# Audio tower with routed experts: tile tables from five, six and eight groups, padding rows between tile loads, shorter VectorE work for norms and logits

## The chip, the cores and the metric

One Trainium2 chip, one of its cores. The metric is the device time of one execution in microseconds (us); a smaller number is better. The kernel before takes 940.53 us, the median of three runs (939.90 to 941.44).

## What is computed

`x` holds 64 sequences of 125 steps with 64 features. A convolution over 5 steps gives 121 tokens of 128 channels per sequence, 7744 tokens in all. Then, in float32:

```python
h = _L0_tok_ref(x, L0_tok_W, L0_tok_b, L0_tok_gamma, L0_tok_beta)   # conv, relu, batch norm
h = h + _L0_attn_ref(_layernorm(h, axis=-1), ...)   # 8 heads: softmax(q v^T / 4) v, Wo, plus its input
h = h + _L0_ffn_ref(_layernorm(h, axis=-1), ...)    # 16 experts in 4 groups of 4
...
for e in range(E):
    h = jax.nn.silu(xf @ W1[e]) * (xf @ W3[e])
    out = out + tw[:, e:e + 1] * (h @ W2[e])
```

`tw` is the routing weight of a token for an expert. A softmax over the 4 groups and one over the 4 experts of each group are cut to the best one or two, so a token goes to one to four experts, 1.94 on average for these inputs.

## The kernel before

**Stages.** The convolution with batch norm runs until about 62 us. Attention follows, one sequence per step, in a software pipeline of steps n = -6 to 73, in which each engine works on several sequences at different depths (`steps`, `step` on each engine). The experts run as tiles of 512 rows, all of one expert (`tile`). At the end four planes of expert results are summed with the residual.

**A step.** Among VectorE's instructions of a step are: the statistics of a sequence's tokens (L1136, L1153), the residual (L1140), the logits of one sequence, read from PSUM (L1144), the row minima of the attention scores (row_low, L1177), shift1 and rstd1 (L1185, L1187), the two normed activations xn from PSUM (L1190) and xn2 from SBUF (L1195), and the residual's first part (L1201). 1/sigma comes from GpSimd (L743) for two steps at once. SyncE copies each xn2 (60 KB) into `rows`, the token rows that are scattered later (L569), and every eighth step the residual to `out` (L572). xn2 has two buffers, so VectorE waits, before L1195 in step n, until the copy of sequence n - 9 has landed (L1194). That copy was issued in step n - 2.

**Routing.** Eight sequences form a group; there are eight groups. Group g is routed by VectorE in parts 0 to 7 (`route_part`), part 0 at the end of step 8g + 16 and the others in steps 8g + 17 to 8g + 21; the last group's parts come after the last step, with the x_lo of tile 0 (L1448, `x_rest`) between its parts 3 and 4. The routing counts how many rows each expert has so far (`next_row`) and gives each token a row in its expert's region of `routed` in HBM. GpSimd then scatters the rows with 32 indirect DMAs for each group (L770), four in a step up to step 63 and two after that, and the rest behind the last step. `group_marker` (L759) stands before each group's first scatter.

**Tables.** For each tile, two tables say which expert it belongs to and at which row it starts (`tile_e_i`, `tile_row_i`). The first table has 12 tiles that are already full after six groups (`early_tiles`, built in step 62: L1372 to L1391 are 17 small instructions; spread over the partitions by TensorE, read in step 64, converted in `tables_of`). The second (`late_tiles`, after all eight groups) has the rest and is built in VectorE's work on tiles 0 and 1.

**Loads.** All DMAs but GpSimd's are issued in order by SyncE into one queue. After the last step it issues tile 0's weights (1536 KB), waits for the scatters of six groups, and issues tile 0's rows (328 KB) and weights and rows of tiles 1 to 3. Then it writes 16 blocks of padding rows, one behind each expert's last row (328 KB each, L598). Then come the loads of tile 4 and on, each issued when a slot is free (four slots): weights after the last product of tile t - 4, rows after its transposes and row ids. `late` waits for the pads and for the last scatters before tile 12's load.

**Tiles.** TensorE transposes the rows of tile t + 1 in the first of four chunks of tile t (`x_transpose`, L934), and multiplies with high and low halves (L920 to L922). Chunk 2 and later ones need VectorE's product of the chunk two before (L1488). VectorE writes results into `y_rows`: 12 buffers for tiles 0 to 11, of which four are used again in turn from tile 12 on. So VectorE waits in tile t, from 12 on, before L1466, until the results of the buffer's last tile have landed: those of tile t - 12 for tiles 12 to 15, and of tile t - 4 from 16 on. GpSimd writes them with four indirect DMAs a tile (L788) behind a `marker` (L754), in program order after all scatters.

```python
            load_weights(0, 0)
            sp.wait_ge(scattered[0], 16 * SCATTERS * EARLY_GROUPS + 16)
            load_rows(0, 0)
```

## Time and profile before

| what | us |
|---|---|
| median of three runs | 940.53 |
| profiled execution, its own time | 940.12 |
| its span, first to last instruction | 938.3 |
| TensorE matmuls busy | 733.1 (78%) |
| VectorE busy | 743.4 (79%) |
| ScalarE busy | 584.4 (62%) |
| GpSimd busy | 540.2 (58%) |

```profile
## 2 busy tenths in 40 slices
PE   6957888878786878787631799999999999998200
...
DVE  0458998999999999999783688888788888886295
...
POOL 2057655127777767787777777887445454544400
PEclk9978999999899999999855899999999999999655
DMA  8888764448332323232346997768766766663299
```

The span is cut into 40 slices of 23.5 us. Each digit is the busy share of an engine in tenths (9 is 90% or more); PEclk is TensorE's granted clock in tenths of full speed. PE is TensorE, PEld its weight loads, DVE is VectorE, ACT ScalarE, POOL GpSimd, SP SyncE. Attention takes slices 3 to 19, the tiles 21 to 36. Between them, in slices 20 and 21, TensorE has its lowest share before the end.

### The profile page before, as it was taken

The numbers are of one execution on the slowest core, as the hardware profiler recorded it, in microseconds if no ns is written. First come the engines' busy times: TensorE is split into PE (matmuls) and PEld (weight loads), VectorE is DVE, ScalarE is ACT, GpSimd is POOL, SyncE is SP. The second block draws the span as 40 slices with busy tenths as digits, with TensorE's granted clock in tenths as the row PEclk, the third lists the DMA queues.
The fourth block names the chain that finished last, engine by engine and source line by source line (L and its number), as shares of the span: only waits on it lengthen the run. The fifth ranks groups of instructions, "written<-read, shape, count | busy, mean of one in ns | idle before, by whom it ended". The sixth has DMA issues, their size and how long they took to land.

```text
span 938.3 us, 17531 instructions
## 1 busy us (share of the span) xinstructions
PE 733.1 (78%) x4700; PEld 548.7 (58%) x4700; DVE 743.4 (79%) x2151; ACT 584.4 (62%) x1500; POOL 540.2 (58%) x609
## 2 busy tenths in 40 slices
PE   6957888878786878787631799999999999998200
PEld 2315666656665666565521678888788888876200
DVE  0458998999999999999783688888788888886295
ACT  1437999979797989798511356666666666664100
POOL 2057655127777767787777777887445454544400
PEclk9978999999899999999855899999999999999655
DMA  8888764448332323232346997768766766663299
GB/s 217 345 328 316 261 208 185 171 148 282 102 89 63 84 56 87 61 99 65 82 113 235 372 325 253 281 231 355 298 249 213 256 217 247 231 232 107 87 424 366
DMA packets 59448, 195.67 MB, mean 209 GB/s; under 512 B 13236, under 2 KB 30189, under 8 KB 52333
## 3 DMA queue, kind: packets, MB, share of 16 engines
q1 hardware_dynamic: 42268, 164.34, 48.9%
q0 software_dynamic: 17104, 30.44, 10.6%
q8 instruction: 34, 0.56, 0.2%
q14 instruction: 42, 0.34, 0.1%
HBM read 109.73 MB, written 80.98 MB: 203 GB/s over the span
## 4 chain that ended last, share of the span: by engine, by line
PE 40%; POOL 17%; DVE 14%; issue 10%; DMA 8%; ACT 6%; SPq 3%; DVEq 0%; POOLq 0%; ACTq 0%
POOL routed L770 14%; DMA resid<-planes 4%; PE scores_ps L920 3%; PE scores_ps L921 3%; PE scores_ps L922 3%; PE pt_ps L921 3%; PE pt_ps L922 3%; PE pt_ps L920 3%; DVE row_low L1177 3%; PE proj_ps L813 2%; ACT probs L1021 2%; PE dve_ps L813 2%; PE act_ps L934 2%; PE dve_ps L950 2%; PE o_ps L922 2%
## 5 line engine op out<-in xcount | busy, mean ns | idle before, releaser
L770 POOL DMA_INDIRECT routed<-rows_all,slots x256 | 265.2, 1036 | 81.8 <-issue 81.8
L788 POOL DMA_INDIRECT planes<-resid,out_ids x148 | 155.2, 1049 | 39.5 <-issue 35.1
L1067 ACT ACTIVATE hid_hi<-resid 128x512 fp32r<-128x512 f32 x148 | 93.7, 633 | 109.1 <-DVE resid L1488 109.1
L1021 ACT ACTIVATE probs<-scores_ps,row_low 121x121 f32<-121x121 f32 x512 | 137.5, 408 | 2.1 <-DVE row_low L1177 1.8
L1488 DVE TENSOR_TENSOR resid<-resid,pt_ps 128x512 f32<-128x512 f32 x148 | 101.7, 687 | 42.0 <-PE pt_ps L922 32.8
L1453 DVE TENSOR_TENSOR hid_lo<-resid,hid_hi 128x512 fp32r<-128x512 f32 x148 | 102.7, 694 | 20.6 <-ACT hid_hi L1067 17.0
L1086 ACT ACTIVATE resid<-scores_ps 128x512 f32<-128x512 f32 x148 | 88.5, 598 | 36.7 <-PE scores_ps L922 35.0
L1050 ACT ACTIVATE v_heads<-act_ps,bv_heads,head_mask 128x121 f32<-128x121 f32 x256 | 101.4, 568 | 0.0
L841 PE MATMUL scores_ps<-v_heads,q_cm 64*121 64x484 f32 x256 | 70.1, 619 | 25.8 <-ACT probs L1021 24.4
L1177 DVE TENSOR_REDUCE row_low<-scores_ps 121x8 f32<-121x968 f32 x64 | 74.1, 1157 | 3.2 <-PE scores_ps L841 2.6
L866 PE MATMUL pt_ps<-ident,probs 121*121 121x121 f32 x512 | 75.0, 292 | 0.0
L1029 ACT ACTIVATE probs_t<-pt_ps 121x484 f32<-121x484 f32 x128 | 71.5, 660 | 1.5 <-PE pt_ps L866 1.5
L858 PE MATMUL o_ps<-probs_t,v_tok 121*32 121x121 f32 x1024 | 40.1, 273 | 41.1 <-DVE att L1170 41.1
L866 PEld LDWEIGHTS pt_ps<-ident,probs 121*121 121x121 f32 x512 | 62.7, 195 | 12.0 <-issue 12.0
L920 PE MATMUL scores_ps<-x_hi,w_slot 128*128 128x512 f32 x148 | 65.8, 445 | 4.6 <-issue 2.8
L754 POOL TENSOR_TENSOR marker<-eps_t 128x1 f32<-128x1 f32 x37 | 8.9, 240 | 93.6 <-DVE resid L1477 93.3
L921 PE MATMUL scores_ps<-x_lo,w_slot 128*128 128x512 f32 x148 | 59.5, 402 | 0.0
L922 PE MATMUL scores_ps<-x_hi,w_slot 128*128 128x512 f32 x148 | 59.2, 400 | 0.0
L921 PE MATMUL pt_ps<-x_lo,w_slot 128*128 128x512 f32 x148 | 59.0, 399 | 0.0
L922 PE MATMUL pt_ps<-x_hi,w_slot 128*128 128x512 f32 x148 | 58.8, 397 | 0.0
L920 PE MATMUL pt_ps<-x_hi,w_slot 128*128 128x512 f32 x148 | 58.5, 395 | 0.0
L858 PEld LDWEIGHTS o_ps<-probs_t,v_tok 121*32 121x32 f32 x1024 | 24.4, 109 | 51.9 <-issue 46.2
(220 smaller groups left out, 1904.9 us busy)
## 6 DMA issues: line engine op xcount, KB each, us to landing
w_slot<-halves_w SPq DMA_DIRECT2D x38, 1536.0 KB, 7.3
halves_w<-w_slot SPq DMA_DIRECT2D x14, 1536.0 KB, 6.0
rows_all<-routed SPq DMA_DIRECT2D x38, 328.0 KB, 7.0
planes<-zeros SPq DMA_DIRECT2D x12, 968.0 KB
w_raw<-expert_w SPq DMA_DIRECT2D x11, 768.0 KB, 8.4
conv_in<-planes SPq DMA_DIRECT2D x8, 968.0 KB, 13.8
resid<-planes SPq DMA_DIRECT2D x8, 968.0 KB, 19.1
routed<-pad_rows SPq DMA_DIRECT2D x16, 328.0 KB, 10.3
```

The costliest lines, as they stand in the source:

```text
L770: pool.indirect_dma_start(out=routed, out_offset=bass.IndirectOffsetOnAxis(ap=slots[:, g, i:i + 1], axis=0), in_=rows[:, g * R + i % R, :] ...
L788: pool.indirect_dma_start(out=planes, out_offset=bass.IndirectOffsetOnAxis(ap=out_ids[:, at, s:s + 1], axis=0), in_=y_rows[:, at, s, :], i ...
L866: mm = pe.transpose(pt_ps[0:SEQ, h // 4, (h % 4) * SEQ:(h % 4 + 1) * SEQ], probs[:, (u - 1) % 2, h, :], ident[0:SEQ, 0:SEQ])
L920: pe.matmul(ps, w_h, x_h, start=start, stop=False)
L921: pe.matmul(ps, w_h, x_l, start=False, stop=False)
L922: return pe.matmul(ps, w_l, x_h, start=False, stop=stop)
L1021: ex = nc.scalar.activation(probs[:, u % 2, h, :], scores_ps[0:SEQ, h // 4, (h % 4) * SEQ:(h % 4 + 1) * SEQ], ACT.Exp, bias=row_low[:, u % ...
L1050: cp = nc.scalar.activation(v_heads[:, u % 2, h, :], vT_ps, ACT.Identity, bias=bv_heads[:, h:h + 1], scale=head_mask[:, h:h + 1])
L1067: nc.scalar.activation(hid_hi[:, c, :], hid[:, c % 2, :], ACT.Copy).then_inc(hid_hi_done, 1)
L1177: nc.vector.tensor_reduce(row_low[:, p, :].rearrange("p (a h) -> p a h", a=2), scores_ps[0:SEQ, :, 0:4 * SEQ].rearrange("p a (h j) -> p a ...
L1453: nc.vector.tensor_tensor(hid_lo[:, c, :], hid[:, c % 2, :], hid_hi[:, c, :].bitcast(F32), ALU.subtract).then_inc(hid_ready, 1)
L1488: nc.vector.tensor_tensor(hid[:, c % 2, :], silu[:, c % 2, :], up_ps[c % 2], ALU.mult).then_inc(hid_done, 1)
```

## The change

- The first tables are two: six tiles from the rows of five groups (`TABLE_GROUPS[0]`), built in step 54, and six more from those of six groups, built in step 62. One function `tiles_of(k)` builds each table, the late one included. The early ones have 21 instructions each. Scatters count on three semaphores: groups 0 to 4, group 5, groups 6 and 7.
- SyncE issues the weight loads of tiles 0 and 1 in step 66, behind that step's copy of xn2. After the last step it waits for five groups' scatters, issues the rows of tiles 0 and 1, and then weights and rows of tiles 2 and 3. Before tile 6 it waits for the second table and for group 5's scatters.
- The 16 blocks of padding rows are written four at a time before the loads of tiles 8, 9, 10 and 11.
- VectorE computes shift1 and rstd1 for two sequences in every second step. xn and xn2 are a scalar_tensor_tensor with 1/sigma as a broadcast second tensor, in place of a tensor_scalar with two scalars per partition. The logits of four sequences gather in PSUM and are read at once in every fourth step; TensorE waits for that read alone.

The diff, cut to its core:

```diff
-EARLY_GROUPS = 6
-EARLY_TILES = 12
+TABLE_GROUPS = (5, 6)
+TABLE_TILES = 6
+EARLY_TABLES = len(TABLE_GROUPS)
+EARLY_TILES = EARLY_TABLES * TABLE_TILES
...
-    return is_group(g, EARLY_GROUPS - 1) and v == at
-
-
+    if isinstance(g, int) and g + 1 in TABLE_GROUPS and v == at:
+        return TABLE_GROUPS.index(g + 1) + 1
+    return 0
+
+
+def first_table(g, v, at):
+
+    return is_group(g, TABLE_GROUPS[0] - 1) and v == at
...
 def table_of_group(g):
...
+    return len([i for i in TABLE_GROUPS if g >= i])
...
+PAD_STEPS = 4
...
-                if early_table(g - 1, v, 1):
+                if is_group(g, TABLE_GROUPS[-1]) and v == 1:
                     sp.wait_ge(table_ready, 1)
                     for k in range(4):
                         sp.wait_ge(early_out[k], 32 if k == 0 else 16)
                     sp.wait_ge(split_out[0], 16 * stores_of(EXPERTS, 0))
                     sp.wait_ge(split_out[1], 16 * stores_of(EXPERTS, 1))
                     sp.wait_ge(h_ready, BATCH)
+                    load_weights(0, 0)
+                    load_weights(1, 1)
             steps(sp, step, route, unrolled=True)
 
-            load_weights(0, 0)
-            sp.wait_ge(scattered[0], 16 * SCATTERS * EARLY_GROUPS + 16)
+            sp.wait_ge(scattered[0], 16 * SCATTERS * TABLE_GROUPS[0] + 16)
             load_rows(0, 0)
-            for t in range(1, ROWS):
+            load_rows(1, 1)
+            for t in range(2, ROWS):
                 load_weights(t, t)
                 load_rows(t, t)
-            sp.wait_ge(row_ends_ready, 1)
-            sp.wait_ge(pads_made, 1)
-            for e in range(EXPERTS):
-                end = sp.value_load(ends_i[0:1, e:e + 1], min_val=UNUSED + e * CAP, max_val=UNUSED + e * CAP + N_TOK)
-                sp.dma_start(routed[ds(end, TILE), :].rearrange("(p s) c -> p s c", s=SUB),
-                             pad_rows[:]).then_inc(pads_in, 16)
+
+            def write_pads(first, n):
+                if first == 0:
+                    sp.wait_ge(row_ends_ready, 1)
+                    sp.wait_ge(pads_made, 1)
+                for e in range(first, first + n):
+                    end = sp.value_load(ends_i[0:1, e:e + 1], min_val=UNUSED + e * CAP, max_val=UNUSED + e * CAP + N_TOK)
+                    sp.dma_start(routed[ds(end, TILE), :].rearrange("(p s) c -> p s c", s=SUB),
+                                 pad_rows[:]).then_inc(pads_in, 16)
 
             def load_tile(t, u):
+                if is_tile_no(t, TABLE_TILES):
+                    sp.wait_ge(table_ready, 2)
+                    sp.wait_ge(scattered[1], 16 * SCATTERS * (TABLE_GROUPS[1] - TABLE_GROUPS[0]))
+                if isinstance(t, int) and EARLY_TILES - PAD_STEPS <= t < EARLY_TILES:
+                    write_pads((t - EARLY_TILES + PAD_STEPS) * (EXPERTS // PAD_STEPS), EXPERTS // PAD_STEPS)
                 if since(t, ROWS):
                     load_weights(t, u)
                     load_rows(t, u)
@@ -608,7 +636,7 @@
 
             def late():
                 sp.wait_ge(pads_in, 16 * EXPERTS)
-                sp.wait_ge(scattered[1], 16 * SCATTERS * (ROUTES - EARLY_GROUPS))
+                sp.wait_ge(scattered[EARLY_TABLES], 16 * SCATTERS * (ROUTES - TABLE_GROUPS[-1]))
             rounds_end, rest = tiles(sp, load_tile, lambda t, u: load_tile(t, u % ROWS), late, unrolled=True)
...
-                    in_=rows[:, g * R + i % R, :], in_offset=None).then_inc(scattered[0 if g < EARLY_GROUPS else 1], 16)
+                    in_=rows[:, g * R + i % R, :], in_offset=None).then_inc(scattered[table_of_group(g)], 16)
...
-                    need(pe, logits_done, n - 9)
+                    if ok(n - 9) and (n - 9) % LOGIT_RING == LOGIT_RING - 1:
+                        pe.wait_ge(logits_done, (n - 9) // LOGIT_RING + 1)
...
                     if early_table(g, v, 6):
-                        spread_out(1, table_ps, 2 * EARLY_TILES)
+                        spread_out(early_table(g, v, 6), table_ps, 2 * TABLE_TILES)
                     if early_table(g, v, 7):
-                        pe.wait_ge(spread_read, 1)
+                        pe.wait_ge(spread_read, early_table(g, v, 7))
...
-                        mm = pe.matmul(logit_ps, cm3[:, (u - 1) % 2, 2, :], route_sb[:], start=True, stop=True)
+                        mm = pe.matmul(logit_ps[:, (n - 8) % LOGIT_RING, :], cm3[:, (u - 1) % 2, 2, :], route_sb[:], start=True, stop=True)
...
-                if has3:
-                    nc.vector.tensor_tensor(logits[:, (u - 9) % R, :], logit_ps,
-                                            route_b, ALU.add).then_inc(logits_done, 1)
+                if has3 and (n - 9) % LOGIT_RING == LOGIT_RING - 1:
+                    first = (n - 9) % R - (LOGIT_RING - 1)
+                    nc.vector.tensor_tensor(logits[:, first:first + LOGIT_RING, :], logit_ps,
+                                            route_b.unsqueeze(1).broadcast_to([SEQ, LOGIT_RING, LOGITS]), ALU.add).then_inc(logits_done, 1)
...
                 if early_table(g, v, 7):
-                    read_spread(1, table_ps, 0, EARLY_TILES)
+                    k = early_table(g, v, 7)
+                    read_spread(k, table_ps, (k - 1) * TABLE_TILES, TABLE_TILES)
...
-                    nc.vector.scalar_tensor_tensor(out=shift1[:, n + 3:n + 4], in0=mv[:, then, 0, 0:1], scalar=-1.0, in1=rstd[:, then, 0:1],
-                                                   op0=ALU.mult, op1=ALU.mult)
-                    nc.vector.tensor_scalar(rstd1[:, p:p + 1], rstd[:, then, 0:1], 1.0, None, ALU.add).then_inc(shift1_done, 1)
+                    if (n + 3) % NORM_LAG == 0:
+                        pair = slice(then, then + NORM_LAG)
+                        nc.vector.scalar_tensor_tensor(out=shift1[:, n + 3:n + 3 + NORM_LAG], in0=mv[:, pair, 0, 0], scalar=-1.0,
+                                                       in1=rstd[:, pair, 0], op0=ALU.mult, op1=ALU.mult)
+                        nc.vector.tensor_scalar(rstd1[:, pair], rstd[:, pair, 0], 1.0, None, ALU.add).then_inc(shift1_done, 1)
                 need_step(dve, tr3_done, n - 2, TR3_FIRST, TR3_LAST)
                 if has1:
-                    nc.vector.tensor_scalar(xn[:, x, :], h_tok, mv[:, then, 0, 0:1], rstd[:, then, 0:1],
-                                            ALU.subtract, ALU.mult).then_inc(xn_ready, 1)
+                    nc.vector.scalar_tensor_tensor(out=xn[:, x, :], in0=h_tok, scalar=mv[:, then, 0, 0:1],
+                                                   in1=rstd[:, then, 0:1].broadcast_to([SEQ, D]),
+                                                   op0=ALU.subtract, op1=ALU.mult).then_inc(xn_ready, 1)
                 if old2:
                     if ok(n - 9):
                         dve.wait_ge(row_landed[(n - 9) % 2], rows_landed(n - 9, (n - 9) % 2))
-                    nc.vector.tensor_scalar(xn2[:, r2, :], resid[:, n - 7, :], mv[:, then, 1, 0:1], rstd[:, then, 1:2],
-                                            ALU.subtract, ALU.mult).then_inc(xn2_ready, 1)
+                    nc.vector.scalar_tensor_tensor(out=xn2[:, r2, :], in0=resid[:, n - 7, :], scalar=mv[:, then, 1, 0:1],
+                                                   in1=rstd[:, then, 1:2].broadcast_to([SEQ, D]),
+                                                   op0=ALU.subtract, op1=ALU.mult).then_inc(xn2_ready, 1)
                 if has1:
 
 
-                    need(dve, shift1_done, n + 3)
-                    nc.vector.scalar_tensor_tensor(out=resid[:, n + 3, :], in0=h_tok, scalar=rstd1[:, p:p + 1], in1=bo_row,
+                    dve.wait_ge(shift1_done, (n + 3) // NORM_LAG + 1)
+                    nc.vector.scalar_tensor_tensor(out=resid[:, n + 3, :], in0=h_tok, scalar=rstd1[:, then:then + 1], in1=bo_row,
...
-                if k == 2:
-                    table_step(nc.vector.tensor_tensor(tile_at[:, 2:3], tile_at[:, 2:3], lead[:, 0:1], ALU.add))
+                table_step(nc.vector.tensor_tensor(tile_at[:, 2:3], tile_at[:, 2:3], lead[:, 0:1], ALU.add))
...
-            def early_tiles():
-
-                whole_tiles(0)
-                table_step(nc.vector.tensor_tensor_scan(last_tile[:], ones_e[:], n_tiles[:], 0.0, ALU.mult, ALU.add))
-                table_step(nc.vector.tensor_tensor(lead[:], n_tiles[:], last_tile[:], ALU.subtract))
-                table_step(nc.vector.tensor_scalar(lead[:], lead[:], float(EARLY_TILES), 0.0, ALU.add, ALU.max))
-                table_step(nc.vector.tensor_tensor(early_done[:], lead[:], n_tiles[:], ALU.min))
-                table_step(nc.vector.tensor_scalar(n_tiles[:], n_tiles[:], -1.0, None, ALU.mult))
-                spread_over(1, n_tiles[:], 0, EARLY_TILES)
-
-            def late_tiles():
-
-                whole_tiles(TILE - 1)
+            def tiles_of(k):
+
+                early = k <= EARLY_TABLES
+                whole_tiles(0 if early else TILE - 1)
                 table_step(nc.vector.tensor_tensor(n_tiles[:], n_tiles[:], early_done[:], ALU.subtract))
                 table_step(nc.vector.tensor_tensor_scan(last_tile[:], ones_e[:], n_tiles[:], 0.0, ALU.mult, ALU.add))
                 table_step(nc.vector.tensor_tensor(lead[:], n_tiles[:], last_tile[:], ALU.subtract))
+                if early:
+                    table_step(nc.vector.tensor_scalar(take[:], lead[:], float(TABLE_TILES), 0.0, ALU.add, ALU.max))
+                    table_step(nc.vector.tensor_tensor(take[:], take[:], n_tiles[:], ALU.min))
                 table_step(nc.vector.tensor_tensor(lead[:], lead[:], early_done[:], ALU.add))
                 last = EXPERTS - 1
                 table_step(nc.vector.tensor_tensor(jump[:, 0:last], lead[:, 1:EXPERTS], lead[:, 0:last], ALU.subtract))
-                spread_over(2, jump[:], EARLY_TILES, TABLE - EARLY_TILES)
+                if early:
+                    table_step(nc.vector.tensor_tensor(early_done[:], early_done[:], take[:], ALU.add))
+                first = (k - 1) * TABLE_TILES
+                spread_over(k, jump[:], first, TABLE_TILES if early else TABLE - EARLY_TILES)
```

## Rows read from the trace of the kernel before

**Rows 1.** busy time by stage: engines, granted clock, DMA share, GB/s

```profile
508.00:540.00 32.00, 22.82 (x83) 17.61 (x83) 20.85 (x64) 11.88 (x20) 24.69 (x25) 0.73 1.02 374
...
600.00:700.00 100.00, 98.79 (x472) 79.44 (x471) 82.81 (x172) 62.12 (x107) 65.16 (x74) 1.00 0.75 279
```

**Rows 2.** TensorE's timeline at the hand-over: start, length, idle before

```profile
507.77 1.12 PE L934 MATMUL act_ps<-ident,rows_all 128*128 128x128 f32 x4 [20.40 <-DMA rows_all<-routed]
...
516.87 1.12 PE L934 MATMUL act_ps<-ident,rows_all 128*128 128x128 f32 x4 [3.41 <-DMA rows_all<-routed]
...
520.34 0.63 PE L920 MATMUL scores_ps<-x_hi,w_slot 128*128 128x512 f32 x1
```

**Rows 3.** the chain of waits before tile 0's rows: start, length, what

```profile
501.13 2.60 DMA routed<-rows_all,slots
```

**Rows 4.** VectorE's timeline, last steps to the first product of tile 0

```profile
482.34 0.35 DVE L1195 TENSOR_SCALAR xn<-resid,mv,rstd 121x128 f32<-121x128 f32 x1
...
509.55 0.69 DVE L1448 TENSOR_TENSOR x_lo<-act_ps,x_hi 128x512 fp32r<-128x512 f32 x1 [13.49 <-ACT x_hi L1073]
...
516.72 0.68 DVE L1488 TENSOR_TENSOR resid<-resid,pt_ps 128x512 f32<-128x512 f32 x1
```

**Rows 5.** GpSimd's timeline: the markers of tiles 0 and 12

```profile
587.59 0.43 POOL L754 TENSOR_TENSOR marker<-eps_t 128x1 f32<-128x1 f32 x1
...
656.39 0.19 POOL L754 TENSOR_TENSOR marker<-eps_t 128x1 f32<-128x1 f32 x1 [2.40 <-DVE resid L1477]
```

**Rows 6.** VectorE's timeline in one step of attention

```profile
189.99 0.18 DVE L1144 TENSOR_TENSOR logits<-o_ps,rowp 121x20 f32<-121x20 f32 x1
...
190.09 0.28 DVE L1153 BATCH_NORM_STATS2 stat<-resid 121x6 f32<-121x128 f32 x1
...
192.03 0.15 DVE L1185 SCALAR_TENSOR_TENSOR shift<-mv,rstd 121x1 f32<-121x1 f32 x1
...
192.16 0.40 DVE L1190 TENSOR_SCALAR xn<-dve_ps,mv,rstd 121x128 f32<-121x128 f32 x1
...
192.47 0.34 DVE L1195 TENSOR_SCALAR xn<-resid,mv,rstd 121x128 f32<-121x128 f32 x1
...
192.73 0.35 DVE L1201 SCALAR_TENSOR_TENSOR resid<-dve_ps,rstd,rowp 121x128 f32<-121x128 f32 x1
...
192.99 0.34 DVE L1207 SCALAR_TENSOR_TENSOR q_a<-proj_ps,colp,rope_sb 128x121 f32<-128x121 f32 x1
```

**Rows 7.** VectorE's timeline, row minima of steps 38 and 40

```profile
304.71 1.16 DVE L1177 TENSOR_REDUCE row_low<-scores_ps 121x8 f32<-121x968 f32 x1
...
314.67 1.16 DVE L1177 TENSOR_REDUCE row_low<-scores_ps 121x8 f32<-121x968 f32 x1
```

**Rows 8.** SyncE's timeline: a copy of step 66, the last store, the pads

```profile
472.43 0.75 SPq L569 DMA_DIRECT2D rows_all<-xn  x1
...
486.32 0.54 SPq L572 DMA_DIRECT2D out<-resid  x1
...
515.05 24.01 SPq L598 DMA_DIRECT2D routed<-pad_rows  x16
```

**Rows 9.** the chain of waits near 136 us

```profile
136.01 9.71 DMA rows_all<-xn
```

**Rows 10.** VectorE's waits from 130 to 487 us: total us, times, longest

```profile
DVE xn L1195 <- DMA rows_all<-xn: 2.3, 1, 2.3
```

**Rows 11.** the page's DMA issues: count, size, median us from issue to landing

```profile
w_slot<-halves_w SPq DMA_DIRECT2D x38, 1536.0 KB, 7.3
...
routed<-pad_rows SPq DMA_DIRECT2D x16, 328.0 KB, 10.3
```

**Rows 12.** VectorE's timeline: the table's first instruction, the one behind it

```profile
453.19 0.17 DVE L1372 TENSOR_TENSOR n_tiles<-next_row,region 128x16 f32<-128x16 f32 x1
...
456.70 0.34 DVE L1140 SCALAR_TENSOR_TENSOR resid<-dve_ps,shift,resid 121x128 f32<-121x128 f32 x1
```

**Rows 13.** VectorE's timeline: the row weights of tile 16

```profile
678.36 0.35 DVE L1460 SCALAR_TENSOR_TENSOR rows_all<-expert_no,tile_e,rows_all 128x128 f32<-128x128 f32 x1
```

More of the change, by code:

```diff
@@ L92 @@
 NORM_LAG = 2
+LOGIT_RING = 4
 def is_group(g, only):
@@ L202, in audio_tower @@
         shift1 = sb("shift1", [SEQ, BATCH])
-        rstd1 = sb("rstd1", [SEQ, 2])
+        rstd1 = sb("rstd1", [SEQ, 2 * NORM_LAG])
         xn = sb("xn", [SEQ, 2, D])
@@ L249, in audio_tower @@
         pad_rows = sb("pad_rows", [P, SUB, ROW])
-        part_no = sb("part_no", [P, 2])
+        part_no = sb("part_no", [P, EARLY_TABLES + 1])
         ones_f = sb("ones_f", [P, P])
@@ L258, in audio_tower @@
         early_done = sb("early_done", [P, EXPERTS])
+        take = sb("take", [P, EXPERTS])
         lead = sb("lead", [P, EXPERTS])
@@ L361, in audio_tower @@
         spread_done, spread_read = sem("spread_done"), sem("spread_read")
-        scattered = [sem(f"scattered{i}") for i in range(2)]
+        scattered = [sem(f"scattered{i}") for i in range(EARLY_TABLES + 1)]
         ends_ready, pads_in, table_ready, resid_out = sem("ends_ready"), sem("pads_in"), sem("table_ready"), sem("resid_out")
@@ L446, in tiles @@
                 late()
-            eng.wait_ge(table_ready, 2)
+            eng.wait_ge(table_ready, EARLY_TABLES + 1)
             if unrolled:
@@ L574, in route @@
             def route(g, v):
-                if early_table(g + 1, v, R - 1):
+                if first_table(g + 1, v, R - 1):
                     sp.wait_ge(tables, 1)
@@ L668, in _ @@
             pool.memset(jump[:], 0.0).then_inc(pool_link, 1)
-            pool.iota(part_no[:], pattern=[[-EARLY_TILES, 2]], base=0, channel_multiplier=1,
+            pool.memset(early_done[:], 0.0).then_inc(pool_link, 1)
+            pool.iota(part_no[:], pattern=[[-TABLE_TILES, EARLY_TABLES + 1]], base=0, channel_multiplier=1,
                       allow_small_or_imprecise_dtypes=True).then_inc(pool_link, 1)
@@ L965, in tile @@
                     if is_tile_no(t, 0) and c == 0:
[L966 removed]
+                        pe.wait_ge(logits_done, BATCH // LOGIT_RING)
                         counts(LAST)
@@ L1238, in route @@
                 if early_table(g, v, 5):
-                    early_tiles()
+                    tiles_of(early_table(g, v, 5))
                 if early_table(g, v, 7):
-                    tables_of(1, 0, EARLY_TILES)
+                    k = early_table(g, v, 7)
+                    tables_of(k, (k - 1) * TABLE_TILES, TABLE_TILES)
             def route_part(g, which):
```

27 lines of the change are left out of this document (14 added, 13 removed).

## Prediction

> **What bounds the kernel now.** I read the busy time by stage first, then the timelines of TensorE and VectorE around the hand-over from attention to the expert tiles, then the chain of waits, then GpSimd and the DMA issues.
>
> From 600 us on the tiles are bound by TensorE: it is busy 98.8 of 100 us at full clock [rows 1]. So a tile that starts earlier ends the kernel earlier, one for one, unless a tile later has to wait for data. The hand-over is where time is lost. TensorE idles 20.40 us until 507.77, for the rows of tile 0, and then 3.41 us for those of tile 1 [rows 2]. What released the load of tile 0 is the 192nd scatter, which went out at 501.13 and took 2.60 [rows 3]. VectorE had finished the first part of the last group's routing and sat 13.49 us, from 496.06, before the x_lo of tile 0 [rows 4]. GpSimd issues scatters without a pause through this time and on to 587.6, and then works off a backlog of tiles until tile 12 [rows 5].
>
> Attention is bound by VectorE in the steps with routing, five of eight (the instructions in rows 6 follow without a gap), and by ScalarE in the other three: two such steps take 9.96 us [rows 7].
>
> **The change, part by part.**
>
> *Tile 0 from five groups' rows.* 160 scatters are enough, and the 160th is out before the marker of the sixth group, about 50 us before it is wanted. The load then goes out when SyncE leaves the last step, just behind its store at 486.32 [rows 8]. From the landed scatter to the transposes of tile 0 it now takes 507.77 - 503.73 = 4.0 us, so rows are there at about 491, before VectorE asks at 496.06. VectorE becomes the bound: x_lo(0) moves from 509.55 to 496.1, 13.5 us. From x_lo to the first product of tile 0 VectorE takes 516.72 - 509.55 = 7.17 us, whatever the rows do [rows 4], so that product is at 503.2 and done at 503.9. TensorE's third chunk needs it. Before, that chunk began at 520.34, behind the 3.41 us for tile 1's rows [rows 2]; these are now loaded right behind tile 0's, well before use. Gain: 520.34 - 503.9 = **16.4 us**. I take 0.4 off: those matmuls last 0.63 us, at the half clock (1.2 GHz) after the idle time, and the second chunk's product follows a little late. Bounds: 13.5 (no use of tile 1's early rows) to 17.
>
> *Two weight loads moved into step 66.* This is the part that costs. SyncE issues tiles 0's and 1's weights (1536 KB each) right behind the copy that starts at 472.43 and lasts 0.75 [rows 8], so near 474.4 and 476. The next copies of normed rows (xn to rows_all, 60 KB) come behind them in the same queue, and VectorE waits for the copy of two steps ago before it overwrites xn. The trace shows that case once: such a copy behind a 1536 KB store and a 768 KB load took 9.71 us [rows 9], and VectorE waited 2.3 us for it [rows 10]. Here 3072 KB lie ahead. One such load takes 7.3 us alone [rows 11]; the second adds 1.57 MB at between 374 GB/s, the mean of the burst at 508 to 540 [rows 1], and about 220 (an estimate from the 9.71 us), 4.2 to 7.2 us. So the copy lands at 474.4 + 11.5 to 14.5 = 485.9 to 488.9, and VectorE's step 69 wants it at 482.34 [rows 4]: a wait of 3.5 to 6.5 us. All of VectorE's tail up to x_lo(0) lies behind it, so it is paid in full. I take **-4.8 us**; 0 if the copies pass the loads, 8 if both are slow.
>
> *Leaner norms and logits.* What counts is the distance between starts [rows 6]. Shift and 1/sigma+1: 192.16 - 192.03 = 0.13 a step, now once for two steps with two columns: 0.065 saved. xn from PSUM as a tensor_scalar takes 0.31, the scalar_tensor_tensor of the residual 0.26: 0.05 saved. xn2 from SBUF takes 0.26 as it is: nothing saved. Logits 0.10 a step, now one of 80 columns in four (about 0.2, between the 0.10 of 20 and the 0.26 of 128 columns): 0.05 saved. In all 0.17 a step, in 5 steps of 8, in 6 groups: 5.1 us. In the steps bound by ScalarE it is hidden. Bounds 2 (broadcast operand slower) to 7.
> The rows show that the gain differs with the source: 0.31 from PSUM, 0.26 from SBUF, with the same operation [rows 6]. The Trainium skill (VectorE: DVE Perf Modes, the perf-mode tier table) says that fp32 tensor_scalar runs at 2x from SBUF, and that an operation with two tensors, or with a PSUM source, runs at 1x. The trace agrees: 128 columns differ by 0.05, where half of them at the 0.96 GHz of that page would be 0.067. By that rule the new xn2 could lose 0.07 a step against its fixed part, 2 us over the 30 steps, and the sum would be 930.
>
> *One more table.* It is built in step 54 with 21 instructions. The old one has 17 in 456.70 - 453.19 = 3.51 us [rows 12], so 4.3 us, and reading and converting it adds about 1.1 in step 56. These steps are bound by ScalarE, which hides some 1.5 of it: 3.9 on the path (2.5 to 5.4). The table in step 62 grows by 4 instructions, 0.8. Near the end TensorE no longer waits for each single logits read: +0.5. Attention in all: 5.1 - 3.9 - 0.8 + 0.5 = **+0.9 us** (-3 to +4).
>
> *Table 2 and its scatters, the late table.* Tile 6 waits for the 192nd scatter, landed by 504; its load is issued after 530. No cost. The late table stays in tile 0 at its old price.
>
> *Pads between tile loads.* Before, 16 pads of 328 KB took SyncE 24.0 us from 515.05 on [rows 8], ahead of tile 4's load. Now four go ahead of each load of tiles 8 to 11, into time in which SyncE waits for a free slot (a tile is 9.2 us, four pads issue in 4.5 to 7.5). They cost only if the DMA engines are full: 1536 + 328 + 4 x 328 KB = 3.25 MB in 9.2 us is 350 GB/s, some 400 with the scatters, against the 374 that the burst moved [rows 1]. A lag of about 1 us a tile is covered by loads issued more than a tile ahead. I take 0 (0 to 5).
>
> *GpSimd's backlog.* Its scatters end at 587.6 as before, perhaps 3 us earlier. Tile 12's rows are taken up at 656.39 - 2.40 = 654.0 [rows 5], issued by 659.4 and landed by 662 to 666. Tile 16 reuses its buffer; VectorE reaches that at 678.36 [rows 13], now 12.1 us earlier, 666. No cost; at a gain of 16 it would cost up to 3.
>
> **Sum.** 16.0 - 4.8 + 0.9 = 12.1 us off the profiled execution's 940.1 (span 938.3, 1.8 around it): **928.0**. The median of the runs shown, 940.53, is 0.4 above the profiled one.
>
> Does it do what it says? The reference's own routing, counted on its inputs, gives 9 whole tiles in the first five groups and 13 in six, so 6 and 12 are there, and no table entry is wasted; 37 tiles in all, as before.
>
> **Rivals.**
> - *A, the forecast*: 924 to 931.5, chance 0.60.
> - *B, the copies don't wait behind the weights.* For it: the two loads may run near 400 GB/s in an idle stretch, and the queue's transfers are spread over 16 engines. Against: the 9.71 us [rows 9]. 940.1 - 16.9 = 923.2, and up to 1.5 us of backlog at tile 16: 921 to 924. Chance 0.17.
> - *C, supply stalls in tiles 8 to 12 or 16.* The pads' lag adds up beyond the lead of the row loads. For it: the burst ran at the DMA engines' limit [rows 1], and landings of pads took 10.3 us [rows 11]. 928 + 3 to 5: 931 to 934. Chance 0.13.
> - *D, attention loses.* Broadcast operands at half speed and a dip of the clock behind the new table: +3 to +6 us, 931 to 934 if alone. Chance 0.06.
> - *E, slower.* Place: the four tiles with pads. If pads, weights and expert scatters together get less than about 260 GB/s, the 15.2 MB of those tiles take 58 us for 37, of which the loads' lead covers 7: 14 us lost, 942. It decides at about 270 GB/s, where the loss equals the gain of 12.1. Against it: 374 GB/s in the same mix. Chance 0.04, of which about half ends within 0.2% of before.
>
> A measurement of this kernel tells about 0.2%, 1.9 us, from no change. A to D all lie beyond that. Range: 921.5 to 933.5. Faster 0.95, same 0.02, slower 0.03.
>
> **What would show it.** Right: TensorE's idle before tile 0 near 10 us, VectorE's 13.49 before x_lo gone, a wait of VectorE's xn on the DMA of rows_all of 3 to 6 us near 482, no wait of TensorE for tile 1's rows, tiles 9.2 us apart. Step costs: starts 0.26 apart for both xn lines. Wrong: a wait of VectorE's w_row at tile 16 for GpSimd's DMA (backlog), a wait of TensorE on rows_all in tiles 7 to 11 (pads), or row_low distances longer than before (attention).

## The result and the profile after

The changed kernel takes 932.84 us (median of 4 runs, 929.97 to 933.72), the kernel before beside it 940.72: a ratio of 0.9909, with 95% interval 0.9892 to 0.9927, so 7.9 us or 0.9% faster. In a later comparison (c1 below) the ratio was 0.9884 (0.9858 to 0.9910). The forecast was 928.0, a gain of 12.1: the sign and the range held, and the first gain is 4.2 us smaller than forecast.

VectorE's timeline at the hand-over, and then TensorE's, of the changed kernel (the lines that answer to rows 4 and 2):

```profile
459.47 1.16 DVE L1209 TENSOR_REDUCE row_low<-scores_ps 121x8 f32<-121x968 f32 x1
...
464.04 0.35 DVE L1170 SCALAR_TENSOR_TENSOR resid<-dve_ps,shift,resid 121x128 f32<-121x128 f32 x1 [3.15 <-PE o_ps L941]
...
490.21 0.35 DVE L1230 SCALAR_TENSOR_TENSOR xn<-resid,mv,rstd 121x128 f32<-121x128 f32 x1 [4.76 <-DMA rows_all<-xn]
...
503.56 0.67 DVE L1481 TENSOR_TENSOR x_lo<-act_ps,x_hi 128x512 fp32r<-128x512 f32 x1
```

```profile
501.62 1.11 PE L964 MATMUL act_ps<-ident,rows_all 128*128 128x128 f32 x4 [6.77 <-DMA rows_all<-routed]
...
511.49 0.47 PE L950 MATMUL scores_ps<-x_hi,w_slot 128*128 128x512 f32 x1 [1.80 <-DVE resid L1521]
...
522.61 0.84 PE L859 MATMUL dve_ps<-spread,ones_f 128*128 128x142 f32 x2 [4.96 <-DVE spread L1427]
...
603.01 0.65 PE L964 MATMUL act_ps<-ident,rows_all 128*128 128x128 f32 x4 [0.96 <-DMA rows_all<-routed]
```

Three things are as forecast. TensorE's idle time for the rows of tile 0 fell from 20.40 us to 6.77 [rows 2], where near 10 was forecast, and the wait for tile 1's rows is gone. VectorE goes into x_lo of tile 0 without its 13.49 us of waiting [rows 4]. And the new wait is there: 4.76 us for the copy of normed rows, where 4.8 was forecast. TensorE's third chunk starts at 511.49 in place of 520.34 [rows 2], 8.85 us earlier, where the sum had 12.1.

What the forecast did not have stands in the same lines. Step 63's row minimum starts at 459.47; before, it started at 458.01, so attention is 1.5 us later at that point and not 0.4 earlier (5.1 - 3.9 - 0.8). VectorE then waits more for TensorE (3.15 us at 464.04). In the tiles, TensorE waits 0.96 us for the rows of tile 10, and its wait for the late table is 4.96, before 4.00.

Busy time by stage (columns: window, length, busy us and instructions of PE, PEld, DVE, ACT, POOL, then granted clock, DMA share, GB/s), as in rows 1:

```profile
508.00:540.00 32.00, 24.97 (x101) 19.19 (x100) 23.71 (x71) 12.44 (x22) 24.68 (x25) 0.89 0.52 174
600.00:700.00 100.00, 98.21 (x466) 78.78 (x465) 81.69 (x171) 61.46 (x106) 69.93 (x80) 1.00 0.81 309
```

The burst at the hand-over is down from 374 to 174 GB/s [rows 1], since the pads left it. The tiles from 600 on stay bound by TensorE.

### The profile page after: what moved, and what is told of

Read it like the earlier page. It is cut to its first block, busy times and chain, and to the rows that moved or that the text cites. A ratio compares the mean times of both kernels' runs of the same rounds, so it can differ in the third digit from the quotient of the medians.

```text
span 930.8 us, 17460 instructions
## 1 busy us (share of the span) xinstructions
PE 736.4 (79%) x4702; PEld 551.6 (59%) x4702; DVE 737.6 (79%) x2070; ACT 585.2 (63%) x1500; POOL 540.7 (58%) x610
## 4 chain that ended last, share of the span: by engine, by line
PE 40%; DVE 26%; issue 11%; ACT 10%; DMA 9%; POOL 2%; SPq 1%; DVEq 0%; POOLq 0%; ACTq 0%
DVE row_low L1209 4%; DMA resid<-planes 4%; ACT probs L1051 4%; PE scores_ps L950 3%; PE scores_ps L952 3%; PE scores_ps L951 3%; PE pt_ps L952 3%; PE pt_ps L951 3%; PE pt_ps L950 3%; ACT v_heads L1080 2%; DMA rows_all<-xn 2%; PE o_ps L950 2%; PE o_ps L952 2%; PE dve_ps L980 2%; PE o_ps L951 2%
## 5 line engine op out<-in xcount | busy, mean ns | idle before, releaser
L1045 ACT ACTIVATE o_sb<-o_ps 128x242 f32<-128x242 f32 x64 | 25.4, 397 | 48.9 <-PE o_ps L887 48.6
```

## The experiments

Each starts from the changed kernel unless it says otherwise. c1, t2, t3 and p1 were timed on one chip, l1, l2, l3 and n1 on a second, b1, b2 and t1 on a third, each time with the kernel before beside them. Executions of one kernel are up to 11 us apart in these comparisons, so the ratio to the kernel before is given for each, and local questions are read from the distances in the traces, which are of one execution each.

**c1: the changed kernel again.** No edit.

> The changed kernel itself once more, as a measure for the three beside it. Both theories: 932.8 if the chip is like the first; attention's steps without a fall of the clock repeat within 0.1 us, and what varies between executions is in which steps the granted clock falls to half (1.6 to 2 us each).

Measured: 929.56 us, ratio 0.9884 (0.9858 to 0.9910). Its row minima, steps 49, 54 and 63:

```profile
363.64 1.17 DVE L1209 TENSOR_REDUCE row_low<-scores_ps 121x8 f32<-121x968 f32 x1
...
397.71 1.16 DVE L1209 TENSOR_REDUCE row_low<-scores_ps 121x8 f32<-121x968 f32 x1
...
457.10 1.16 DVE L1209 TENSOR_REDUCE row_low<-scores_ps 121x8 f32<-121x968 f32 x1
```

The last is at 457.10, 0.9 us ahead of the kernel before and 2.4 ahead of the first execution of the same kernel. That difference is there before attention's first step: the row minimum of step 0 is at 75.50 here, at 78.38 in the first execution and at 78.28 in the kernel before. From step 0 to step 63 the two executions take 381.60 and 381.09, and the kernel before 379.73. So an execution can be some 3 us late by what happens before step 0, and this one is ahead of the kernel before at step 63 for that reason alone. Its span, 927.5, is 10.8 below that of before. From here on I compare distances.

**l1, l2, l3: the two weight loads of step 66.** l1 moves both behind the last step, l2 only tile 1's, l3 leaves them where they are but issues them from ScalarE.

```
 # l1                                   # l2                        # l3 (route step of ScalarE)
-load_weights(0, 0)   (step 66)        -load_weights(1, 1)         +for t in range(2):
-load_weights(1, 1)   (step 66)        ...                         +    e = act.value_load(...)
 ...                                    load_rows(0, 0)            +    act.dma_start(w_slots[t]..., halves_w[ds(e, 1)]...)
+load_weights(0, 0)                     load_rows(1, 1)            -load_weights(0, 0)   (SyncE)
 load_rows(0, 0); load_rows(1, 1)      +load_weights(1, 1)         -load_weights(1, 1)   (SyncE)
+load_weights(1, 1)
```

> The changed kernel with the weight loads of tiles 0 and 1 moved back behind SyncE's last step (tile 0's ahead of the row loads, tile 1's behind them). Theory (the copies of normed rows stand behind 3 MB of weights in SyncE's queue): the wait of VectorE's xn2 on the DMA of rows_all, 4.76 us at 490.21 in the changed kernel, is gone, all of VectorE's tail comes 4.8 us earlier, x_lo of tile 0 at 498.8 in place of 503.56, and the time falls by 4.5 to 4.8, to 928.2. Rival 1 (weights late instead): issued near 487, they land 7.3 us later or, with rows and a second load beside them, after 498: TensorE waits for w_slot at the first product and only 1 to 3 us are gained, 930 to 932. Rival 2 (the supply of later tiles takes it back): x_lo of tile 0 is 4.8 earlier, but TensorE waits for rows_all in tiles 8 to 12 or 16 grow by as much, and the time stays at 932.8.

> The changed kernel with one of the two weight loads (tile 0's) left in step 66 and tile 1's moved behind the first row loads. Theory (queue behind weights): one load takes 7.3 us, the copy behind it lands at about 477.8 + 7.3 + 0.5 = 485.6, VectorE asks at 485.44: wait 0 to 1 us in place of 4.76, time 928.5 to 929.5. Rival (any weight load in the queue costs the same, by its descriptors or by its issue): the wait stays at 3 us or more, time 931 or above.

> The changed kernel with the two weight loads issued at the same step by ScalarE, so in ScalarE's DMA queue and not in SyncE's. Theory (order within the queue makes the wait): the copies pass the weights, the wait of VectorE's xn2 for rows_all falls from 4.76 to under 1 us, time 928 to 929. Rival (the 16 DMA engines are shared, so the copies are held up whatever the queue): the wait stays at 3 to 5 us, time 932 to 933. Both allow for about 0.2 us more on ScalarE for the issue.

Measured: l1 932.84 us, ratio 0.9881 (0.984 to 0.9923); l2 925.75, 0.9837 (0.9792 to 0.9881); l3 930.31, 0.9871 (0.9844 to 0.9898). The chains of waits name the copy: first the changed kernel, then l2, then l3 (start, length, what).

```profile
479.40 10.69 DMA rows_all<-xn
```

```profile
473.69 7.83 DMA rows_all<-xn
```

```profile
475.96 11.27 DMA rows_all<-xn
```

A copy of 60 KB takes 10.69 us behind two weight loads and 7.83 behind one. With one load VectorE waits 0.9 us for it in place of 4.76; from step 63's row minimum to x_lo of tile 0 it is 40.42 us in l2 and 44.09 in the changed kernel, 3.7 less. By the ratios l2 is 0.5% below c1, with overlapping intervals. With the loads in ScalarE's queue, issued at 474.88 and done issuing at 476.35, a copy issued by SyncE at 475.96 still takes 11.27, and VectorE waits 4.33. So it is not the order within SyncE's queue that holds the copy: my words in the prediction, that the copies "come behind them in the same queue", name the wrong cause for the right number. The Trainium skill (DMA: Bandwidth & Descriptors, section "Issuing engines are not separate DMA queues") says that transfers issued by SyncE, ScalarE and GpSimd run on the same 16 DMA engines and interleave. l3 agrees with the first half, as the loads hold up the copy from another engine's queue too; the small copy did not get an early turn by interleaving, since it took as long as in the shared queue.

l1 is rival 1 of its expectation. The wait for the copy is gone, and x_lo of tile 0 still comes at 503.96, since now its rows are late:

```profile
490.72 0.40 SPq L565 DMA_DIRECT2D w_slot<-halves_w  x1
492.25 1.91 SPq L573 DMA_DIRECT2D rows_all<-routed  x2
```

```profile
502.17 1.12 PE L964 MATMUL act_ps<-ident,rows_all 128*128 128x128 f32 x4 [12.41 <-DMA rows_all<-routed]
```

Issue to use of the rows is 9.9 us behind a weight load, and 5.9 in the changed kernel (495.71 to 501.62), which has none in front. I had expected the weights to be late; it was the rows behind them. So two loads in step 66 cost 4.8 and save as much; one of them (l2) is worth 3.7 of it.

**n1 and b2: the leaner norms and logits.** n1 takes them out of the changed kernel, b2 puts them alone into the kernel before.

```
-nc.vector.scalar_tensor_tensor(out=xn..., in1=rstd[...].broadcast_to([SEQ, D]), ...)      (xn2 alike)
+nc.vector.tensor_scalar(xn..., h_tok, mv[...], rstd[...], ALU.subtract, ALU.mult)
-if (n + 3) % NORM_LAG == 0:   (shift1 and rstd1 for a pair)
+shift1 and rstd1 for one column in each step
-LOGIT_RING = 4
+LOGIT_RING = 1
```

> The changed kernel with norms and logits as before: xn and xn2 by tensor_scalar, shift and 1/sigma+1 each step, logits read each step. Theory (the 0.17 us a step of the slots come through to the end): attention is 4 to 5 us longer, time 936.8 to 938. Rival 1 (in the last steps VectorE waits for TensorE, whose clock is at half there, so most of it is eaten): 0 to 2 us, time 933 to 935. Rival 2 (nothing of it counts, as the queue wait at step 69 is set by the loads' landing, not by VectorE: a later VectorE waits less): the 4 us of attention cancel against a shorter wait, row_low distances are longer, the wait for rows_all is under 2 us, time 933 to 934.

> The kernel before with the leaner norms and logits alone. Theory (before, the hand-over waits for the 192nd scatter, and VectorE has 13.49 us of idle time there; GpSimd scatters without a pause, so faster norms move it only where it waited for a group): tile 0's rows come 0 to 2 us earlier, VectorE's idle time before x_lo of tile 0 grows from 13.5 to 17 or more, time 938.5 to 940.5. Rival (attention's gain comes through by itself): 5 us or more, 935 or below.

Measured: n1 940.75 us, ratio 0.9987 (0.9964 to 1.0009); b2 934.70, 0.9944 (0.9918 to 0.9971). The slots in the changed kernel are as forecast (VectorE's timeline, one step):

```profile
197.96 0.15 DVE L1219 SCALAR_TENSOR_TENSOR shift<-mv,rstd 121x2 f32<-121x2 f32 x1
198.03 0.16 DVE L1221 TENSOR_SCALAR rstd<-rstd 121x2 f32<-121x2 f32 x1
198.10 0.34 DVE L1224 SCALAR_TENSOR_TENSOR xn<-dve_ps,mv,rstd 121x128 f32<-121x128 f32 x1
198.36 0.34 DVE L1230 SCALAR_TENSOR_TENSOR xn<-resid,mv,rstd 121x128 f32<-121x128 f32 x1
```

The start of xn to that of xn2 is 0.26 (0.31 before, [rows 6]), and the pair of small operations takes 0.14 once in two steps. The next start after xn2 is 0.26 later too (191.32 to 191.58 in the same timeline), as with tensor_scalar: the broadcast operand costs nothing. The Trainium skill (VectorE: DVE Perf Modes, the perf-mode tier table) gives fp32 tensor_scalar from SBUF twice the rate of an operation with two tensors; the 0.07 a step that this would have cost did not appear. So the 0.05 between the two sources of a tensor_scalar in rows 6, which the prediction took as agreement with that table, is not explained by it: a scalar_tensor_tensor takes 0.26 from either source. Over the 30 steps with routing (17 to 61), row minimum to row minimum, I sum the distances of the traces (us):

```
                      before   changed   n1 (old norms)   b2 (before, leaner)
30 steps with routing 203.94   198.88    203.83           199.10
steps 54 to 56         15.28    20.90     22.80            15.23
steps 0 to 63         379.73   381.09    391.59           375.22
```

Leaner norms save 203.94 - 198.88 = 5.06 us in those steps; 5.1 was forecast. The figure moves with the execution: it is 3.15 in c1, and 4.84 in b2, where the tables are those of before. But from step 0 to step 63 n1 is 10.5 us behind the changed kernel, twice that. The rest sits in single steps. From step 6 to step 14, where the copy's wait of rows 10 falls, it takes 46.59 us, as in the kernel before (46.54), against 44.45 in the changed kernel and 44.46 in c1. Steps 22 and 38 take 6.10 and 6.25 in place of 4.59, steps 54 to 56 another 1.9. The step of 6.32 in the kernel before (step 30) shows what such a step is: the granted clock is 0.66 from 256 to 260, and VectorE waits 1.77 us for o_ps. So leaner norms were worth more than their slots. That is more than the chance of one execution: over eleven runs the ratio of n1 is 1.0% or 9.7 us above that of c1, the intervals apart, and its 940.75 lies above the 936.8 to 938 of its theory. Which of these steps are long in every execution of n1, no run here shows.

b2 misses its theory and comes out at its rival: it is 4.8 us below the kernel before beside it (939.45), where 5 or more was the rival's. The idle time before x_lo(0) grew to 15.83, but GpSimd was not independent of attention: its group marker at 453.25 before is at 449.98 here, 3.3 us earlier, x_lo of tile 0 is at 507.69 (509.55), and the last x_lo 4.2 us earlier. The part was worth 0.6% alone (b2) and 1.0% within the changed kernel (n1 against c1), of 0.9 to 1.2% in all, so it carries half of the gain or more: with the hand-over changed and old norms (n1) nothing is left that this measurement can tell.

**t1 and t2: the early tables.** t1 has three tables of four tiles; t2 cuts each early table's chain in two, in steps 54 and 55, 62 and 63.

```
 # t1                                  # t2
-TABLE_GROUPS = (5, 6)                -if early_table(g, v, 5): tiles_of(k)
-TABLE_TILES = 6                      +if early_table(g, v, 5): first 10 steps of tiles_of(k)
+TABLE_GROUPS = (4, 5, 6)             +if early_table(g, v, 6): the rest
+TABLE_TILES = 4                       (spread_out one step later, reading and tables_of in step 0 of the next group)
```

> The changed kernel with three early tables of four tiles (from four, five and six groups), so one table more, in steps 46 to 48. Theory (a table costs its chain and the fall of the clock behind it): row_low distances of steps 46 to 48, 15.2 to 16.4 without a table, become 20.9, as those of steps 54 to 56 in the changed kernel; the time goes up by 5. Rival (the 5.6 us of the table in step 54 were chance, by where the clock fell in that execution): 4 us or less.

> The changed kernel with the chain of each early table cut in two: its first ten instructions in the step where it stood (54 and 62), the rest in the next one, TensorE's part and its reading one step later each. Theory (one chain of 4.3 us stops TensorE and ScalarE long enough for the granted clock to fall to half, which lengthens the two steps after it): with half of it in each of two steps that ScalarE bounds, row_low distances of steps 54 to 56, 20.9 us in the changed kernel and 15.3 before, fall to 17 to 18.5, the clock stays at full in 409 to 413, and the time is 930 to 931 (2 to 3 less). Rival (each instruction of the chain is paid in full wherever it stands, as VectorE is on the path there too): the sum stays at 20.5 to 21.5 and the time at 932.8.

Measured: t1 937.58 us (one run); t2 927.05, ratio 0.9866 (0.9826 to 0.9906). The third table makes steps 46 to 48 take 21.09 us, without it 15.24 (c1) or 16.41 (the changed kernel's first execution): 5.8 or 4.7 for one table. The span is 8.2 above c1's and 4.9 above that of the first execution. Steps 54 to 56 of seven kernels that hold the same table there:

```
before (no table)  changed  c1     l1     l3     t3     l2     p1
15.28              20.90    20.64  20.72  20.92  20.92  19.18  19.21
```

In two of them the table costs 3.9 us, exactly the forecast; in the others 5.4 to 5.6. The windows behind the table tell them apart, first of the changed kernel, then of l2, both of 8 us and starting 0.2 to 0.6 us ahead of the row minimum of step 55:

```profile
408.00:416.00 8.00, 7.06 (x64) 5.67 (x64) 5.74 (x25) 5.44 (x17) 3.99 (x6) 0.79 0.19 51
```

```profile
405.00:413.00 8.00, 7.27 (x80) 5.94 (x81) 7.45 (x31) 6.86 (x24) 6.40 (x7) 1.00 0.23 62
```

The granted clock is 0.79 (so for part of the window at the lower level, 1.2 GHz) in the one and 1.00 in the other. What TensorE did before: from 404 to 408 it was busy 1.31 of 4 us in the changed kernel, while VectorE finished the table's chain and took up what had queued behind it. So the term was right for the chain, and a fall of the clock behind it adds 1.5 to 1.7 us in five of the seven traces. The stop alone does not tell them apart: in the 4 us that begin 4 us behind the row minimum of step 54, TensorE is busy 1.48 us in the changed kernel and 1.47 in l2. What decides stays open.

t2: steps 54 to 56 take 19.89 (forecast 17 to 18.5), and 57 and 58 another 1.0 more, since the reading moved into them. That is close to the rival: the chain is paid wherever it stands. b1 below has the same cut; from step 54 to the end of step 58 it takes 31.01 us and l2, without the cut, 31.19, t2 32.89 and the changed kernel 32.92. The gain came from the other table: step 62 takes 4.88 in place of 7.04, and the end of attention changed, from 450 to 480 us (c1, then t2):

```profile
450.00:480.00 30.00, 18.50 (x137) 15.92 (x137) 21.41 (x81) 10.47 (x34) 19.43 (x23) 0.62 0.34 91
```

```profile
450.00:480.00 30.00, 14.77 (x143) 12.43 (x143) 24.32 (x93) 10.74 (x34) 22.54 (x27) 0.76 0.51 158
```

TensorE is busy 14.77 us with 143 matmuls in place of 18.50 with 137 (clock 0.76 and 0.62), and VectorE's waits for o_ps from 447 to 484 are 2.0 us in place of 6.7 (3.9 before). From row minimum 54 to x_lo of tile 0 it is 99.39 in t2 and 104.07 in c1. From row minimum 62 to the moment at which VectorE asks for the copy it is 28.66 in t2 and 28.69 in b1, and 32.98 to 33.96 in the nine traces with the new table in one piece in step 62 (30.48 before). So the cut there is worth 4 us or more in the traces. By the ratios t2 is only 0.2% or 1.7 us below c1, with overlapping intervals.

**t3 and p1: the late table and the pads.** t3 hands out the late table's chain, three instructions a chunk, over tiles 0 to 2; p1 writes two pads ahead of each load of tiles 4 to 11.

```
 # t3                                                        # p1
-if is_tile_no(t, 0) and c == 3: tiles_of(3)                -PAD_STEPS = 4
+if (is_tile_no(t, 0) and c == 3) or is_tile_no(t, 1):      +PAD_STEPS = 8
+    three steps of tiles_of(3)      (spread_out and reading in tile 2)
```

> The changed kernel with the late table's chain in pieces of three instructions over the chunks of tiles 0, 1 and 2, TensorE's part in tile 2 and the conversion in tiles 2 and 3. Theory (the chain in one piece stops TensorE for 4.96 us at 522.61 and is followed by matmuls at half clock, 6 us in all): TensorE's idle of 4.96 goes, x_lo of tile 2 comes 22 us behind that of tile 0 (27.6 in the changed kernel), and if the later tiles' rows keep up the time falls by 5, to 928. Rival (supply takes it back): the rows of tiles 10 or 16 come no earlier, so TensorE's wait for rows_all at tile 10, 0.96 us, grows to 4 or more, and the time falls by 0 to 2, to 931 to 932.8.

> The changed kernel with two pads ahead of each load of tiles 4 to 11, in place of four ahead of those of tiles 8 to 11. Theory (four pads ahead of a load delay the rows of tile 10): TensorE's wait for rows_all at 603.01 (0.96 us, and 1.1 us in the distance of x_lo 8 to 10) is gone, time 931.7. Rival 1 (the rows of tile 10 wait for room among the DMA engines in any case, as scatters and weights fill them): the wait stays at 1 us and the time at 932.8. Rival 2 (the first pads wait for the last group's row counts and hold up the load of tile 4): TensorE waits for w_slot or rows_all at tile 4 or 5, time 933.5 to 936.

Measured: t3 926.87 us, ratio 0.9841 (0.9806 to 0.9877); p1 930.28, 0.9888 (0.9865 to 0.9911). x_lo of tiles 0 and 2, in the changed kernel and then in t3:

```profile
503.56 0.67 DVE L1481 TENSOR_TENSOR x_lo<-act_ps,x_hi 128x512 fp32r<-128x512 f32 x1
...
531.18 0.68 DVE L1481 TENSOR_TENSOR x_lo<-act_ps,x_hi 128x512 fp32r<-128x512 f32 x1
```

```profile
504.72 0.67 DVE L1510 TENSOR_TENSOR x_lo<-act_ps,x_hi 128x512 fp32r<-128x512 f32 x1
...
526.20 0.68 DVE L1510 TENSOR_TENSOR x_lo<-act_ps,x_hi 128x512 fp32r<-128x512 f32 x1
```

That is 27.62 and 21.48 us, and from the x_lo of tile 0 to that of tile 37 it is 359.80 (358.83 in c1) and 353.11: 5.7 to 6.7 gained in the trace, and kept. By the ratios it is 0.43% or 4.0 us less than c1, with overlapping intervals. The late table was there before the change too, so this explains little of the miss: TensorE idled 4.00 for it before and 4.96 after. p1: x_lo of tile 6 to tile 10 takes 36.95 in place of 38.13 (37.72 in c1), and the wait at tile 10 is gone, 0.8 to 1.2 us; in the time it can't be told (the traced execution, 925.34, is the fastest of its six, and in it the clock stayed at full behind the table of step 54). So four pads ahead of one load do hold up the rows of tile 10.

**b1: four edits at once** (l2, t2, t3 and p1).

> The changed kernel with four edits at once: only tile 0's weights loaded in step 66, the early tables' chains cut in two, the late table in pieces over tiles 0 to 3, two pads ahead of each load of tiles 4 to 11. If nothing else bounds, the single gains add up: 4.7 (queue wait) + 4.5 (tables and the clock behind them) + 6 (late table) + 1.1 (pads) = 16 below the changed kernel's 929.6 on this chip: 913. Theory (GpSimd's backlog bounds the middle): its four stores of tile 12, behind 256 scatters and the stores of twelve tiles, end near 661 whatever attention does, VectorE wants the buffer for tile 16 at about 651, so it waits some 8 to 10 us there and the time is 921 to 924. Rival (the backlog moves with attention): wait under 3 us, 913 to 917.

Measured: 920.89 us, ratio 0.9809 (0.978 to 0.9839): 1.9% below the kernel before, and 0.8% below the changed kernel by the ratios (0.9809 to 0.9884), the intervals apart. The sum of the single gains would be 913; the theory's stop is there:

```profile
658.70 0.29 DVE L1535 TENSOR_REDUCE w_row<-rows_all 128x8 f32<-128x128 f32 x1 [6.08 <-DMA planes<-resid,out_ids]
```

VectorE waits 6.08 us for the stores of tile 12, which stand behind GpSimd's scatters, before it can reuse the buffer in tile 16. The wait is shorter than the 8 to 10 expected, and the time lies 0.1 us below the 921 to 924. It is the place where the next gain has to be sought; moving those buffers was not tried.

## Why the prediction was right, and where it was not

By its steps, with the changed kernel's first execution, and c1 in brackets:

- **Tile 0 from five groups' rows, 16.0 us**: right. The third chunk comes 7.93 us behind x_lo(0), forecast 7.8. With VectorE's tail at its old place the chunk would have come 16.4 [16.3] earlier.
- **Two weight loads in step 66, -4.8 us**: the size right (4.76 [4.60]), the cause in part wrong: the queue is not what holds the copy, the loads are, from any queue (l3).
- **Leaner norms and logits, 5.1 us**: 5.06 [3.15] in the steps with routing. The broadcast operand cost nothing. In the times the part is worth 4.8 us alone (b2) and 9.7 within the changed kernel (n1 against c1), so the term can be too low, and the traces don't say by what.
- **One more table, -3.9 us**: this step failed. It is 3.9 only where the granted clock stays at full; here it was 5.6 [5.4], and such a trace is the more frequent one (five of seven). The prediction had this clock in rival D, at 0.06, and not in the term, where it belonged.
- **The longer table in step 62, -0.8, and "near the end TensorE no longer waits for each single logits read: +0.5"**: the first measured 0.89 in step 62 itself. The rest failed, and it is the largest miss: from row minimum 63 to the moment at which VectorE asked for the copy it is 25.98 [26.36] us, before 24.33, so 1.7 [2.0] lost in place of 0.5 won. It comes with the new tables, and not with the logits or the weight loads. b2, with the leaner logits and the table of before, takes 24.72 us there, so it shows nothing of the 0.5; n1, with the old logits and the new table, takes 26.16; l1, with no loads in step 66, 26.33. t2 and b1, which cut both early tables, take 23.78 and 23.81; that it is the table of step 62 and not that of step 54 is argued from its place. The windows of 12 us behind row minimum 63 show the clock of that stretch, in the kernel before, the changed kernel, b2 and t2:

```profile
458.01:470.01 12.00, 7.71 (x86) 6.95 (x87) 7.35 (x30) 5.86 (x18) 7.29 (x9) 0.86 0.24 67
```

```profile
459.47:471.47 12.00, 8.48 (x82) 7.74 (x82) 6.39 (x27) 5.50 (x17) 8.44 (x10) 0.68 0.23 63
```

```profile
453.71:465.71 12.00, 6.79 (x90) 5.90 (x88) 9.12 (x34) 6.34 (x19) 7.47 (x9) 0.92 0.24 65
```

```profile
454.77:466.77 12.00, 7.14 (x90) 6.39 (x90) 9.24 (x38) 6.17 (x19) 9.38 (x11) 0.95 0.36 97
```

  The granted clock is 0.86, 0.68, 0.92 and 0.95. Rows 1 to 13 held no clock of that stretch, but the page's PEclk row stands at 8 and 5 tenths there (slices 19 and 20).
- **Pads and table 2: 0**. The pads cost 0.8 to 1.2 at tile 10 (rival C's mechanism, at a third of its price or less); the late table costs 0.96 [0.84] more of idle time than before. Against it, tile 4's load no longer stands behind sixteen pads (x_lo of tile 3 to tile 4 takes 9.25 in place of 10.05), and the last x_lo comes 6.57 [9.32] us earlier, the end of the span 7.5 [10.8].
- **GpSimd's backlog: 0**: right for tile 16. Its scatters end 4.3 us later [2.1] than before and not 3 earlier. GpSimd also computes 1/sigma between them, and from 405 to 506 us it waits 10.2 us for VectorE's statistics to do so; in t2, with the tables cut, 3.1.

For attention the sum had +0.9. What the traces give, up to the moment at which VectorE asks for the copy (us gained against the kernel before, 482.34 there [rows 4]):

```
                                     changed, first   c1
up to step 0's row minimum           -0.1             +2.8
steps 0 to 14                        +0.5             +0.5
steps 14 to 63                       -1.9             -2.4
row minimum 63 to step 69's xn2      -1.7             -2.0
in all                               -3.1             -1.1
```

The first line is no property of the change, as two executions of the same kernel differ by 2.9 in it. It takes nothing from the first comparison's trace, and c1's owes it 2.8. The second holds the copy's waits. The sum had 5.1 - 3.9 - 0.8 = +0.4 for the third; it holds 5.1 [3.2] of norms against 5.6 [5.4] and 0.9 of tables, and steps in which the clock fell. The fourth is the tail. So attention came out 4.0 us below the +0.9 of the sum: 2.3 between steps 14 and 63, of which the clock behind the new table is 1.7, and 2.2 in the tail, less 0.5 from steps 0 to 14. Both were argued wrongly. By c1's ratio the changed kernel takes 940.5 x 0.9884 = 929.6, 1.6 above the forecast; by the first comparison it is 4.8 above it. That c1 comes so near is in part luck, as far as its trace shows: from step 0 on its attention lost 3.9 us, and it reached step 0 2.8 us early.

## What to carry to other kernels

Price a serial chain on one engine twice: its length less what hides it, and the fall of TensorE's clock behind it, which here came in five of seven traces at 1.5 to 1.7 us. Cutting the chain in pieces gave nothing at step 54, some 4 us at step 62 and 5.7 or more in tile 0, so look at what stands behind it. A large load moved ahead of small transfers that someone waits for held them up here, whichever of two queues it was in; move one load, not two, and put small urgent loads in front. And before paying for a 1% effect, look at how far two executions of the same kernel are apart at the start of the stretch in question, and let the stretch begin and end where no wait has only moved across its edge.

## What the runs showed of the hardware that was not expected

- A 60 KB copy took 11.27 us when 3 MB of loads issued in another engine's queue a microsecond earlier were in flight, and 10.69 when they were in its own (the wait behind it 4.33 and 4.76 us).
- The same chain of VectorE instructions was followed by a fall of the granted clock (0.79 over 8 us) in five of seven profiled executions and by none (1.00) in two, at a price of 1.5 to 1.7 us.
- Two executions of one kernel stood 2.9 us apart at the row minimum of step 0 (75.50 and 78.38), and their spans are 3.3 us apart (927.5 and 930.8).
